# A fused attention layer on one core: TensorE's side pieces split in halves, the norms' small sums moved off VectorE, K loaded in spread transfers

## What was changed

- The tables of TensorE have three places in a step: after the first score tile, after the second, and after the products with V. The pieces Q, K, V, A and C are cut into two halves and D into four quarters, and the parts are given to places over steps 0 to 31. The other engines' tables are moved to match.
- The two PSUM banks alternate over the pieces other than M; an M piece takes the bank that the next other piece will take too.
- The sum of variance and epsilon and the negated mean of the three norms are two ScalarE copies; the product of negated mean and inverse deviation is a GpSimd multiplication. VectorE did both before.
- The four transfers of K for each half of the heads are issued at four different steps, not together.
- GpSimd no longer passes on the readiness of mask rows off the diagonal; VectorE waits for the transfer itself.
- The low parts of K go to `ctxT` instead of `yT`, with the waits that follow from it.

```diff
-PE_AT = {"T0": 0, "T1": 0, "Q0": 1, "Q1": 2, "K0": 3, "M0": 3, "K1": 4, "V0": 5, "M1": 6, "A0": 7, "A1": 8, "V1": 9,
-         "M2": 11, "B0": 12, "B1": 12, "C0": 13, "C1": 14, "M3": 15, "C2": 15, "C3": 16, "C4": 17, "M4": 18,
-         "C5": 19, "C6": 20, "C7": 21, "M5": 22, "D0a": 23, "D0b": 24, "D1a": 25, "D1b": 26, "M6": 27, "D2a": 27,
-         "D2b": 28, "D3a": 29, "D3b": 30, "M7": 31}
-PE_LATE = {"N": 10}
...
+PE_AT = {"T0": (0, 0), "T1": (0, 0), "Q0a": (1, 0), "Q0b": (1, 1), "Q1a": (2, 0), "M0": (2, 0), "Q1b": (3, 0),
+         "K0a": (3, 1), "K0b": (4, 0), "A0a": (5, 0), "A0b": (5, 1), "A1a": (6, 0), "M1": (6, 0), "A1b": (7, 0),
+         "K1a": (7, 1), "K1b": (8, 0), "V0a": (9, 0), "V0b": (9, 1), "V1a": (10, 0), "M2": (10, 0), "V1b": (11, 0),
+         "B0": (12, 0), "B1": (12, 0), "C0a": (13, 0), "C0b": (13, 1), "C1a": (14, 0), "M3": (14, 0), "C1b": (15, 0),
+         "C2a": (15, 1), "C2b": (16, 0), "C3a": (17, 0), "C3b": (17, 1), "C4a": (18, 0), "M4": (18, 0),
+         "C4b": (19, 0), "C5a": (19, 1), "C5b": (20, 0), "C6a": (21, 0), "C6b": (21, 1), "C7a": (22, 0),
+         "M5": (22, 0), "C7b": (23, 0), "D0a": (23, 1), "D0b": (24, 0), "N": (24, 2), "D0c": (25, 0), "D0d": (25, 1),
+         "D1a": (26, 0), "M6": (26, 0), "D1b": (26, 1), "D1c": (27, 0), "D1d": (27, 1), "D2a": (28, 0),
+         "D2b": (28, 1), "D2c": (29, 0), "D2d": (29, 1), "D3a": (30, 0), "M7": (30, 0), "D3b": (30, 1),
+         "D3c": (31, 0), "D3d": (31, 1)}
...
-DVE_AT = {"z_nmr": (1, 0), "turn1": (2, 1), "M0": (3, 0), "recip1": (3, 1), "scale1": (4, 0), "M1": (6, 0),
-          "y0": (7, 0), "st01": (7, 1), "y1": (8, 0), "st23": (8, 1), "y_agg": (9, 0), "y_nmr": (9, 1), "N": (10, 1),
-          "M2": (11, 0), "M3": (15, 0), "M4": (18, 0), "turn0": (18, 1), "recip0": (19, 1), "scale0": (20, 0),
-          "xs01": (20, 1), "xs23": (21, 1), "M5": (22, 0), "x_agg": (23, 0), "D0": (24, 0), "zs0": (24, 1),
-          "D1": (26, 0), "zs1": (26, 1), "x_nmr": (27, 1), "M6": (27, 0), "D2": (28, 0), "zs2": (28, 1),
-          "D3": (30, 0), "zs3": (30, 1), "M7": (31, 0), "z_agg": (31, 1)}
...
+DVE_AT = {"zs3": (0, 0), "z_agg": (0, 1), "M0": (2, 1), "turn1": (3, 0), "recip1": (3, 1), "scale1": (4, 0),
+          "y0": (5, 1), "st01": (6, 0), "M1": (6, 1), "y1": (7, 0), "st23": (7, 1), "y_agg": (8, 0), "M2": (10, 1),
+          "M3": (14, 1), "xs01": (15, 1), "xs23": (16, 1), "M4": (18, 1), "turn0": (19, 0), "recip0": (19, 1),
+          "scale0": (20, 0), "x_agg": (20, 1), "M5": (22, 1), "N": (24, 1), "D0": (25, 1), "zs0": (26, 0),
+          "M6": (26, 1), "D1": (27, 1), "zs1": (28, 0), "D2": (29, 1), "zs2": (30, 0), "M7": (30, 1), "D3": (31, 1)}
...
-    bank_use = {}
+    bank_use, uses, last = {}, [0, 0], 1
+
+    def take_bank(key, tag):
+        nonlocal last
+        if key in bank_use:
+            return
+        index = 1 - last
+        if tag[0] != "M":
+            last = index
+        bank_use[key] = index, uses[index]
+        uses[index] += 1
+
     for c in range(TJ):
         for tag in START_PIECES:
-            bank_use["start", c, tag] = len(bank_use)
+            take_bank(("start", c, tag), tag if tag[0] != "M" else "T")
     for u in units:
         for i in range(STEPS):
-            for tag in PE_STEPS.get(i, []) + PE_LATE_STEPS.get(i, []):
-                if u.piece(tag) and not (tag[0] == "D" and tag[-1] == "b"):
-                    bank_use[u.n, tag[:2]] = len(bank_use)
+            for phase in range(3):
+                for tag in PE_STEPS.get((i, phase), []):
+                    if u.piece(tag):
+                        take_bank((u.n, tag[:2]), tag)
...
-            def load_k(b, g):
-                for c in (b * TJ + TJ - 2, b * TJ + TJ - 1):
-                    wait_stored(sp, qk_stored[1], c, 48)
-                for r in range(4):
-                    sp.dma_start(k_stack[DH * r:DH * (r + 1), HG * g:HG * (g + 1), :],
-                                 qk_dram[b, r % 2, 1, P * g:P * (g + 1), :]
-                                 .rearrange("(h d) t -> d h t", d=DH)).then_inc(k_loaded[g], 16)
+            def load_k(b, g, r):
+                if r == 0:
+                    for c in (b * TJ + TJ - 2, b * TJ + TJ - 1):
+                        wait_stored(sp, qk_stored[1], c, 48)
+                sp.dma_start(k_stack[DH * r:DH * (r + 1), HG * g:HG * (g + 1), :],
+                             qk_dram[b, r % 2, 1, P * g:P * (g + 1), :]
+                             .rearrange("(h d) t -> d h t", d=DH)).then_inc(k_loaded[g], 16)
...
+                    k = "ab".index(tag[2])
+                    mm = pe.matmul(use.tile[:], wqkv_sb[:, k, o * D + g * P:o * D + (g + 1) * P],
+                                   place.hT[:, k, :], start=(k == 0), stop=(k == KD - 1))
+                    if k < KD - 1:
...
-                    c = int(tag[1])
-                    for k in range(KD):
-                        mm = pe.matmul(use.tile[:], w1_sb[:, k, c * P:(c + 1) * P], yT[:, k, :],
-                                       start=(k == 0), stop=(k == KD - 1))
+                    c, k = int(tag[1]), "ab".index(tag[2])
+                    mm = pe.matmul(use.tile[:], w1_sb[:, k, c * P:(c + 1) * P], yT[:, k, :],
+                                   start=(k == 0), stop=(k == KD - 1))
+                    if k < KD - 1:
...
-                    if u.att:
-                        scores(n, i, 0)
-                    for tag in PE_STEPS.get(i, []):
-                        if u.piece(tag):
-                            piece(u, tag)
-                    if u.att:
-                        scores(n, i, 1)
-                    if s % 2 == 0 and 0 <= s - 4 < UNITS * STEPS:
-                        denominators((s - 4) // 2)
-                    if 0 <= s - LAG < UNITS * STEPS:
-                        weighted_values(s - LAG)
-                    for tag in PE_LATE_STEPS.get(i, []):
-                        if u.piece(tag):
-                            piece(u, tag)
+                    for phase in range(3):
+                        if phase < 2 and u.att:
+                            scores(n, i, phase)
+                        if phase == 2:
+                            if s % 2 == 0 and 0 <= s - 4 < UNITS * STEPS:
+                                denominators((s - 4) // 2)
+                            if 0 <= s - LAG < UNITS * STEPS:
+                                weighted_values(s - LAG)
+                        for tag in PE_STEPS.get((i, phase), []):
+                            if u.piece(tag):
+                                piece(u, tag)
...
+            def add_eps(buffers):
+                mean_var, var_eps, minus_mean = buffers[1:4]
+                act.activation(minus_mean[:], mean_var[:, :, 0], ACT.Copy, scale=-1.0)
+                return act.activation(var_eps[:], mean_var[:, :, 1], ACT.Copy, bias=EPS)
...
-                dve.wait_ge(aggregated, k + 1)
-                dve.tensor_scalar(var_eps[:], mean_var[:, :, 1], EPS, None, ALU.add).then_inc(veps_made, 1)
-
-            def minus_mean(buffers, rstd_made, made, k):
-                dve.wait_ge(rstd_made, k + 1)
-                dve.scalar_tensor_tensor(out=buffers[4][:], in0=buffers[1][:, :, 0], scalar=-1.0, in1=buffers[3][:],
-                                         op0=ALU.mult, op1=ALU.mult).then_inc(made, 1)
 
             def mask_piece(k, p):
                 use = mask_bank(k, p)
                 use.wait_filled(dve)
-                dve.wait_ge(rows_marked, k * PIECES + p + 1)
+                if p // 2 == k % QT:
+                    dve.wait_ge(rows_marked, 2 * k + p % 2 + 1)
+                else:
+                    dve.wait_ge(rows_loaded, 16 * (k * PIECES + p + 1))
...
-            def inverse_deviation(buffers, veps_made, made, k):
-                gp.wait_ge(veps_made, k + 1)
-                gp.tensor_tensor(buffers[3][:], buffers[2][:], minus_half[:], ALU.pow).then_inc(made, 1)
+            def inverse_deviation(buffers, eps_added, rstd_made, nmr_made, k):
+                var_eps, minus_mean, rstd, nmr = buffers[2:]
+                gp.wait_ge(eps_added, k + 1)
+                gp.tensor_tensor(rstd[:], var_eps[:], minus_half[:], ALU.pow).then_inc(rstd_made, 1)
+                gp.wait_ge(rstd_made, k + 1)
+                gp.tensor_tensor(nmr[:], minus_mean[:], rstd[:], ALU.mult).then_inc(nmr_made, 1)
 
             def mark_diagonal(k, p):
-                gp.wait_ge(rows_loaded, 16 * (k * PIECES + p + 1))
-                q = k % QT
-                if p // 2 == q:
+                if p // 2 == k % QT:
+                    gp.wait_ge(rows_loaded, 16 * (k * PIECES + p + 1))
                     for kt in range(PK):
                         at = ((p % 2) * PK + kt) * P
                         tile = adj_rows[:, kt, at:at + P]
                         a = gp.affine_select(out=tile, in_=tile, compare_op=ALU.not_equal, fill=1.0, base=0,
                                              pattern=[[-1, P]], channel_multiplier=1)
```

(160 more changed lines are left out.)

62 lines of the change are left out of this document (24 added, 38 removed), and 14 rows, old and new, of tables (ACT_AT, SP_AT).

## What the kernel has to compute

```python
h = relu(layernorm(x))                              # x: (8, 2048, 256) float32
allowed = (adj > 0) | (adj.swapaxes(1, 2) > 0) | eye # adj: (8, 2048, 2048) int32
q, k, v = heads(h @ Wqkv.T + bqkv)                  # 8 heads of 32
attn = softmax(where(allowed, (q / sqrt(32)) @ k.T, -inf))
a = layernorm(h + (attn @ v) @ Wo.T + bo) * g1 + b1n
f = relu(a @ W1.T + b1) @ W2.T + b2                 # 1024 hidden
out = x + layernorm(a + f) * g2 + b2n
```

## The kernel as it stood

| | |
|---|---|
| median of 3 runs | 4515.38 us (4515.28 to 4519.68) |
| the profiled execution | 4517.6 us, span 4515.8 us |
| TensorE matmul busy | 4096.0 us (91%) |
| VectorE, GpSimd, ScalarE busy | 3371.5 (75%), 3131.5 (69%), 2978.3 us (66%) |
| idle of TensorE ahead of score matmuls (L680) | 310.1 us, of which 307.6 ended by VectorE's masking (L1059) |
| chain that ended last, by engine | PE 65%, DVE 16%, issue 7%, ACT 7%, DMA 3% |

### One profiled run, no edit

The page is one execution under the profiler, slowest core; times in us unless marked ns, Lnnn a source line. Parts: engine busy times, 40 slices in busy tenths (PEclk is TensorE's granted clock), DMA queues, the critical chain, the costliest instruction groups (busy, mean ns, idle before and its releaser), DMA issues.

```text
span 4515.8 us, 61606 instructions
## 1 busy us (share of the span) xinstructions
PE 4096.0 (91%) x23684; PEld 1668.4 (37%) x23684; DVE 3371.5 (75%) x3765; ACT 2978.3 (66%) x3458; POOL 3131.5 (69%) x1512
## 2 busy tenths in 40 slices
PE   5689999999999999999999999999999999899886
PEld 2223333334343333333343333343333333333323
DVE  1477777787778787778778777778777778777773
ACT  3566667776667766667666666766666776566662
POOL 2467777777677776777777777777767777667764
PEclk7899999999999999999999999999999999999998
DMA  6633345333543335333443334433354333522200
GB/s 184 191 98 97 115 140 149 112 105 101 143 133 121 113 104 153 104 117 121 140 131 98 108 121 140 141 115 105 98 140 140 122 116 98 148 81 85 89 24 15
DMA packets 441928, 525.98 MB, mean 116 GB/s; under 512 B 22304, under 2 KB 352032, under 8 KB 441632
## 3 DMA queue, kind: packets, MB, share of 16 engines
q1 hardware_dynamic: 441632, 522.02, 38.4%
HBM read 404.50 MB, written 117.44 MB: 116 GB/s over the span
## 4 chain that ended last, share of the span: by engine, by line
PE 65%; DVE 16%; issue 7%; ACT 7%; DMA 3%; POOL 1%; SPq 1%; DVEq 0%; POOLq 0%; ACTq 0%
PE slot L680 16%; PE ctx_ps L707 14%; DVE probs L1059 10%; PE bank L737 9%; PE den_ps L690 9%; PE bank L745 8%; PE bank L651 5%; ACT slot L965 4%; DVE mask L1041 3%; DMA adj_rows<-in_adj 2%; PE bank L721 2%; PE bank L657 2%; DVE x_var_eps L1028 1%; PE bank L632 1%; ACT mlp L926 1%
## 5 line engine op out<-in xcount | busy, mean ns | idle before, releaser
L1349 POOL TENSOR_TENSOR pairs<-probs 128x1024 f32<-128x1024 f32 x1024 | 2406.9, 2365 | 1109.0 <-DVE probs L1059 1020.0
L1059 DVE TENSOR_TENSOR probs<-slot,mask 128x1024 f32<-128x1024 f32 x2048 | 2484.1, 1220 | 904.1 <-ACT slot L965 833.8
L965 ACT ACTIVATE slot<-slot 128x1024 f32<-128x1024 f32 x2048 | 2067.6, 1010 | 1068.6 <-PE slot L680 1049.0
L680 PE MATMUL slot<-q_stack,k_stack 128*128 128x512 f16 x4096 | 1240.3, 385 | 310.1 <-DVE probs L1059 307.6
L707 PE MATMUL ctx_ps<-probs,v_sb 128*32 128x512 f32 x8192 | 1090.1, 604 | 0.3 <-DVE probs L1059 0.3
L680 PEld LDWEIGHTS slot<-q_stack,k_stack 128*128 128x128 f16 x4096 | 290.5, 98 | 1507.2 <-DVE probs L1059 872.3
L690 PE MATMUL den_ps<-pairs,ones 128*32 128x512 f32 x4096 | 550.5, 610 | 2.5 <-POOL pairs L1349 2.5
L737 PE MATMUL bank<-yT,w_sb 128*128 128x512 f32 x1024 | 487.9, 600 | 1.0 <-ACT yT L918 1.0
L745 PE MATMUL bank<-w_sb,mlp 128*128 128x256 f32 x2048 | 484.4, 380 | 0.9 <-ACT mlp L926 0.9
L745 PEld LDWEIGHTS bank<-w_sb,mlp 128*128 128x128 f32 x2048 | 387.0, 190 | 72.9 <-issue 1.7
L707 PEld LDWEIGHTS ctx_ps<-probs,v_sb 128*32 128x32 f32 x8192 | 214.4, 109 | 531.0 <-issue 443.5
(11 more groups left out here) (91 smaller groups left out, 2475.2 us busy)
## 6 DMA issues: line engine op xcount, KB each, us to landing
adj_cols<-in_adj SPq DMA_DIRECT2D x256, 512.0 KB, 3.5
adj_rows<-in_adj SPq DMA_DIRECT2D x256, 512.0 KB, 3.9
qk_dram<-mlp SPq DMA_DIRECT2D x64, 512.0 KB, 4.9
q_stack<-qk_dram SPq DMA_DIRECT2D x256, 128.0 KB, 3.3
k_stack<-qk_dram SPq DMA_DIRECT2D x56, 512.0 KB, 9.6
y<-h_dram SPq DMA_DIRECT2D x32, 512.0 KB, 4.0
yT<-in_x SPq DMA_DIRECT2D x32, 512.0 KB, 4.1
out<-z SPq DMA_DIRECT2D x32, 512.0 KB, 3.2
```

The costliest lines, as they stand in the source:

```text
L680: mm = pe.matmul(slots[half][:, e, :], k_stack[:, h, kt * P:(kt + 1) * P], q_stack[:, h, :], start=True, stop=True)
L965: act.activation(slots[half][:], slots[half][:], ACT.Exp, scale=EXP_SCALE) \
L1059: dve.tensor_tensor(probs[:, s % PR, 2 * half:2 * half + 2, :], slots[half][:], mask[:, at:at + 1, :].to_broadcast([P, 2, T]), ALU.mult).t ...
L1349: gp.tensor_tensor(pairs[:, m % 2, heads], probs[:, a, heads], probs[:, a + 1, heads], ALU.add) \
```

## Measured

The edit saved 5.3% of the run time.

| | before | changed |
|---|---|---|
| median (4 runs each) | 4517.08 us (4515.28 to 4519.68) | 4277.61 us (4276.88 to 4285.11) |
| profiled execution, span | 4517.6, 4515.8 us | 4285.11, 4283.3 us |
| first score tile starts | 146.9 us | 137.5 us |
| ordinary unit, first score tile to the next unit's | 132.7 us | 127.9 us |
| last unit of a batch (seven of them before the end) | 138.9 to 140.9 us | 127.4 to 127.9 us |

The ratio is 0.9473, with a 95% interval of 0.9457 to 0.9490: 5.3% less time.

A forecast was written before the change was run, and what follows sets the result against it. TensorE was taken to bound the kernel's long middle part; 70% of its 310 us idle ahead of score tiles, 215 us, would return, with a few microseconds from K transfers at batch boundaries: 4300 us, range 4240 to 4420.

The forecast's parts named there:

- the even filling: Side pieces spread over TensorE's even and odd steps: nearly all steps come to 3.7 to 4.2 us, above 3.03.
- TensorE bounds the kernel, and what it loses is ahead of score tiles that wait for VectorE: Middle of the kernel: TensorE busy 1876.09 of 2000 us, losing 124, nearly all to late masks; 215 of 310 us returned.
- A step without a piece pays the 3.03 us that scores, exponential and mask of one slot take: Empty steps such as step 10: second score tile 3.03 us after the one before, TensorE idling 0.90 us; full steps hide it.
- The small sums matter only where a mask was late: VectorE loses three small operations per unit, the one shown 1842 ns in the mean; on the path only behind late masks.
- The spread K transfers are worth a few microseconds at batch boundaries: K transfers issued at different steps: a few microseconds returned at batch boundaries.
- Bank handovers stay small: PSUM banks: D1's bank, emptied only after step 25's second mask, estimated at half a microsecond per unit.
- The way in which the time could have ended slower: Bank handovers behind second masks stall TensorE 6.7 us plus 1.5 in each of 32 units: 4560 us; slower 0.08.
- Step 11 with half a piece keeps a wait: Step 11 of a unit, with half a piece: some idle time ahead of score tiles stays; no size of its own.

## Looking back

### Why the prediction was right, and which of its terms were mis-sized

The time was forecast at 4300 us (4240 to 4420) and came to 4277.61, from 4517.08: a ratio of 0.9473 (0.9457 to 0.9490). The main cause is that TensorE no longer waits for late masks: its idle time ahead of score tiles fell from 310.1 to 100.6 us, 209.5 of the 232.5 us between the spans. Three parts of the change share the gain. Made one after the other: with the small sums of the norms off VectorE alone the kernel took 4445.93 us (74 us less); with the spread K transfers and the direct wait for mask rows as well, 4377.83 us (69 us less again by the ratios); the rest, about 95 us, is the pieces in halves with their new places and banks. So the even filling is the largest part, but 40% of the gain and not nearly all of it. The shares depend on the order: the sums returned 74 us from the old tables, but put back into the changed kernel they cost 37. An estimate from these figures (238 us less 37 and 69) gives the filling some 130 us, 55% of the gain, if it is made before the sums are moved.

- **TensorE bounds the kernel, and what it loses is ahead of score tiles that wait for VectorE.** Right. The forecast took 70% of the 310 us as returned, 215 us; it was 209.5. No row gave the 70%, so that it came so close is luck.
- **A step without a piece pays the 3.03 us that scores, exponential and mask of one slot take.** Right as a mechanism: with the small sums off VectorE and the pieces where they were, waits of 0.5 to 1.4 us stay in steps 0, 6, 10, 12, 18 and 22, the ones without a whole piece, 5.1 us per unit in all, and an ordinary unit takes 130.4 us. In six of the eight waits the tile comes 3.03 to 3.12 us after the one before it in its slot; the other two, 1.4 us together, are for masks that VectorE made behind a piece of the next unit's mask. With the halves, 25 of the 32 steps take 3.68 to 4.13 us, the unit 127.9, and 2.75 us of waits are left. The size was off: the forecast gave the filling 6.7 us in each unit; made last it gave 2.5 in an ordinary one, and the whole change 4.8.
- **The small sums matter only where a mask was late.** This term was too small in the forecast, which gave it no time of its own and counted three operations per unit, where six left VectorE (3765 instructions became 3572, six in each of 32 units and one more). Moved alone they gave 74 us, 2.3 us in each ordinary unit: the waits in steps 1, 11 and 24 had been theirs. Put back into the changed kernel they cost 37 us, so full steps hide only a part. The move isn't free either: ScalarE's copy of the `x` norm waits 2.57 us in an ordinary unit for VectorE, the exponentials behind it start late, and TensorE waits 0.40 us in step 22; with the sums back on VectorE that wait was gone.
- **The spread K transfers are worth a few microseconds at batch boundaries.** This step missed in size. Issued together again in the changed kernel, ahead of the mask rows of their step, they cost 54 us. The mask rows behind them landed some 12 us after their issue instead of 4.2, and the mask piece that needed them held VectorE, and TensorE behind it, for about 4 us. In the kernel before, the last unit of each of seven batches was 6.2 to 8.2 us longer than an ordinary one. Whether four transfers together or their place ahead of the mask rows costs more stays open.
- **Not in the forecast: GpSimd passing on mask rows that it doesn't mark.** With that put back the changed kernel took 0.0032 of the ratio, 14 us, more, all in the start: the first score tile came at 149.1 us, not 137.5, and the first unit took 128.6 us, not 124.1.
- **Bank handovers stay small.** Right. The forecast had half a microsecond per unit for D1, a piece of the MLP's second product; it is 0.29. A0, the first piece of the output projection, waits 0.53 us for a late scaled context, which wasn't foreseen. The way in which the time could have ended slower, bank stalls, is real where the tables don't fit each other: with the halves joined under the new tables the kernel took 4473.10 us, units of 134.4 us, with 4.7 us per unit of waits for banks not yet emptied, where the changed kernel has 0.8.
- **Step 11 with half a piece keeps a wait.** Right in place, in part: TensorE waits 0.4 us each in steps 12 and 13, but the timelines show VectorE at a piece of the next unit's mask (1.21 us) ahead of the mask that ends the first, and ScalarE emptying B (1.44 us) ahead of the exponential that the second stands behind. The largest wait left, 0.70 us in step 21, was not foreseen: the mask that ends it comes behind the scaling of the context, 1.65 us on VectorE. No run tests these three causes.

The total was closer than its terms, and that is luck: one share of all waits ahead of score tiles covered causes that the forecast had not told apart. What stays open is how the 95 us divide over halves, places and the alternation of banks; the run with joined halves doesn't tell, since it brings bank waits of its own.

### What to carry to other kernels

Where an engine is the bottleneck and waits here and there, give each wait its own cause before giving the sum one: the step, what ran on the releaser just before, and what the queue had been issued. Spread side work so that every step outlasts the shortest cycle of its buffers, and move the tables of the engines that empty the buffers with it. Small operations with long mean durations, transfers that stand in a queue ahead of something urgent and waits passed on by an engine that doesn't need them are cheap to move and, made first, were 143 of the 238 us here. A small operation that moves to another engine can stand there too, ahead of that engine's urgent work: look at the idle time in its new row.

### What the runs showed of the hardware

A VectorE operation on 4 columns took 0.17 us or, mostly, more than 2, by what GpSimd was doing. In the kernel before, the sum with epsilon took 170 to 172 ns in the 37 cases in which GpSimd had no operation in progress, and 2153 ns in the median of the 59 in which it had; then it ended some 26 ns after GpSimd's operation did. The two kinds in one unit, with GpSimd's pair sums beside the long one (timelines of VectorE, then GpSimd):

```profile
2035.56 2.16 DVE L1028 TENSOR_SCALAR z_var_eps<-z_mv 128x4 f32<-128x4 f32 x1
...
2074.99 0.17 DVE L1028 TENSOR_SCALAR y_var_eps<-y_mv 128x4 f32<-128x4 f32 x1
```

```profile
2032.82 4.88 POOL L1349 TENSOR_TENSOR pairs<-probs 128x1024 f32<-128x1024 f32 x2 [3.91 <-DVE probs L1059]
```

Both end at 2037.7 us. The Trainium skill, "SBUF — State Buffer", section "Who interferes with whom", has a rule for it: VectorE in a two-port mode, which a `tensor_scalar` can enter, or with two SBUF inputs while GpSimd reads SBUF, needs a pair of ports that it shares with GpSimd, and whichever comes second stands until the first is done. The trace agrees, down to 4 columns (170 against 2153 ns), with VectorE as the second. The same is left in the changed kernel, where the context is scaled by two SBUF inputs (group of VectorE: count, busy us, mean ns):

```profile
L1119 DVE TENSOR_TENSOR ctxT<-ctxT,rden 128x512 f32<-128x512 f32 x64 | 104.8, 1638 | 0.0
```

It took 0.69 us in the one case of 64 in which GpSimd was free and 1.65 us in the median of the others, and A0 waits for it. In the kernel before the mean was 1225 ns, and 1282 with all of the change but the new places of the pieces: the new places made it worse.
